# Pairwise products of features: who issues the first tile's second load, and when the second tile's load is issued

## The edit

ACT issues the load of the first tile's remaining 24 features, as the first instruction of its program. SP issues the first load, waits until it has landed, and then issues the load of the second tile. The stores, the work of the other engines and all sizes stay.

```diff
         def _(sp):
             sp.dma_start(W_x_sb[:, 0:1 + FIRST_LOAD, :], W_x).then_inc(x_landed[0][0], 16)
-            for t in range(TILES):
+            sp.wait_ge(x_landed[0][0], 16)
+            for t in range(1, TILES):
                 for n, (start, end) in enumerate(loads[t]):
-                    if (t, n) == (0, 0):
-                        continue
                     sp.dma_start(x_sb[t][:, start:end, :], x_tiles[t, :, start:end, :]).then_inc(x_landed[t][n], 16)
...
                 last.then_inc(xw_copied, 1)
+
+            for n, (start, end) in list(enumerate(loads[0]))[1:]:
+                act.dma_start(x_sb[0][:, start:end, :], x_tiles[0, :, start:end, :]).then_inc(x_landed[0][n], 16)
 
             copy_xT(0)
```

## The program it belongs to

```python
# x: (2048, 32, 64) f32, W: (64, 64) f32
i_idx, j_idx = jnp.triu_indices(32, k=1)        # 496 pairs i < j
xw = jnp.einsum('bfe,ed->bfd', x, W)
y = xw[:, i_idx, :] * x[:, j_idx, :]            # (2048, 496, 64)
```

## The kernel as it stood

| | |
|---|---|
| time, median of 3 runs | 106.11 us (106.06 to 106.14) |
| profiled execution, span of its slowest core (core 0) | 104.0 us |
| spans of the other cores | 102.4 to 103.8 us |
| DVE busy | 70.8 us (68%) |
| PE busy | 24.2 us (23%) |
| ACT busy | 11.6 us (11%) |
| DMA | 34.66 MB, mean 333 GB/s over the span |

### Profiler output for the unedited kernel

How to read it: one execution, slowest core, us unless ns; L and a number is a source line. 1 busy time by engine, 2 the same in 40 slices (tenths; PEclk the granted TensorE clock), 3 DMA queues, 4 the chain that set the end, 5 groups by cost and what they waited for, 6 DMA issues and landing times.

```text
span 104.0 us, 499 instructions; the slowest of 8 cores (102.4 to 104.0 us)
## 1 busy us (share of the span) xinstructions
PE 24.2 (23%) x160; PEld 20.1 (19%) x160; DVE 70.8 (68%) x66; ACT 11.6 (11%) x29; POOL 0.7 (1%) x6
## 2 busy tenths in 40 slices
PE   0289999999920000000000000000000000000000
PEld 0158888888920000000000000000000000000000
DVE  0029999999999999999999999999990000000000
ACT  4133244443320000000000000000000000000000
POOL 2000000000000000000000000000000000000000
DMA  2999999999999999999999999989989999999860
GB/s 47 265 265 369 413 367 357 325 347 360 357 366 351 358 356 357 343 351 340 368 351 375 346 376 358 384 294 384 377 301 400 372 317 356 362 348 362 321 268 13
DMA packets 3170, 34.66 MB, mean 333 GB/s; under 512 B 352, under 2 KB 480, under 8 KB 1888
## 3 DMA queue, kind: packets, MB, share of 16 engines
q1 hardware_dynamic: 3168, 34.64, 95.5%
HBM read 2.13 MB, written 32.51 MB: 333 GB/s over the span
## 4 chain that ended last, share of the span: by engine, by line
DVE 56%; DMA 16%; issue 1%; DVEq 1%; SPq 0%
DVE products L250 56%; DMA out<-products 9%; DMA W_x_sb<-x 6%; DVEq L87 1%; SPq L139 0%
## 5 line engine op out<-in xcount | busy, mean ns | idle before, releaser
L250 DVE TENSOR_TENSOR products<-xw_sb,x_sb 128x1984 f32<-128x1984 f32 (+30 forms) x31 | 35.3, 1214 | 0.0
L250 DVE TENSOR_TENSOR products<-xw_sb,W_x_sb 128x896 f32<-128x896 f32 (+27 forms) x30 | 31.1, 1115 | 0.0
L183 PE MATMUL xw_ps<-W_x_sb,xT_sb 64*128 64x64 f32 x124 | 15.4, 424 | 0.0
L183 PEld LDWEIGHTS xw_ps<-W_x_sb,xT_sb 64*128 64x128 f32 x124 | 13.9, 325 | 2.6 <-issue 2.3
L250 DVE TENSOR_TENSOR products<-xw_first,W_x_sb 128x960 f32<-128x960 f32 (+3 forms) x5 | 4.6, 964 | 7.1 <-PE xw_first L183 5.9
L213 ACT COPY xw_sb<-xw_ps 128x256 f32<-128x256 f32 (+2 forms) x18 | 5.3, 346 | 9.6 <-PE xw_ps L183 9.6
L206 ACT COPY xT_sb<-xT_ps 128x512 f32<-128x512 f32 (+2 forms) x10 | 5.0, 501 | 8.1 <-PE xT_ps L169 8.1
L169 PE MATMUL xT_ps<-identity,W_x_sb 128*128 128x128 f32 x16 | 4.7, 435 | 4.8 <-DMA W_x_sb<-W_x 4.3
L169 PE MATMUL xT_ps<-identity,x_sb 128*128 128x128 f32 x16 | 4.5, 433 | 0.0
L169 PEld LDWEIGHTS xT_ps<-identity,W_x_sb 128*128 128x128 f32 x16 | 2.8, 214 | 5.3 <-issue 4.3
L169 PEld LDWEIGHTS xT_ps<-identity,x_sb 128*128 128x128 f32 x16 | 2.9, 216 | 0.5
## 6 DMA issues: line engine op xcount, KB each, us to landing
out<-products SPq DMA_DIRECT2D x1, 4480.0 KB, 24.2
out<-products SPq DMA_DIRECT2D x1, 4352.0 KB, 25.6
out<-products SPq DMA_DIRECT2D x2, 2112.0 KB, 13.5
out<-products SPq DMA_DIRECT2D x1, 4160.0 KB, 21.0
out<-products SPq DMA_DIRECT2D x1, 2880.0 KB, 18.0
out<-products SPq DMA_DIRECT2D x1, 2368.0 KB, 13.1
out<-products SPq DMA_DIRECT2D x1, 2240.0 KB, 14.7
out<-products SPq DMA_DIRECT2D x1, 1568.0 KB, 9.9
```

Source lines behind the costliest of these rows:

```text
L183: done = nc.tensor.matmul(to, xT_sb[s % 2][rows, m, :], W_sb[rows, :], start=True, stop=True)
L250: last = nc.vector.tensor_tensor(products[:, place:place + n, :], one.to_broadcast([LANES, n, E]), x_sb[t][:, j:j + n, :], ALU.mult)
```

## Timing with the edit

Change in run time: +2.9%.

With the change the kernel takes 109.07 us, median of 4 runs (108.73 to 109.46), against 106.09 us (105.93 to 106.14) before in the same session: 3.0 us or 2.9% slower, ratio 1.0289 with a 95% interval of 1.0238 to 1.0340. The forecast was 106.2 us.

What follows compares the result with a forecast made beforehand. The prediction took the DMA engines, nearly full from 2 us on, to bound the kernel. It added a 0.1 us hole to 106.11 us, with no gain elsewhere, for 106.2 us, between 105.6 and 107.0.

Steps and rivals of the forecast that it cites:

- the DMA engines bound the kernel: Whole kernel: DMA engines nearly full from 2 us; an early vector wait costs nothing by itself, idle DMA moments do.
- the wait is harmless where the first load lands near 4.1 us: Before the second tile's load: landing at 4.1 us, bytes from 5.4 us, before the others end at 6.3; hole 0.
- the landing of the first load beside the rest: Start: sharing engines, the first load moves up to twice 288 KB, landing at 4.1 to 5.3 us; hole likeliest 0.1 us.
- A side case of the forecast: Start: engines alternate row by row, first load lands near 6.5 us, hole about 1.2 us, kernel 107.3 us; slower overall 0.37.
- The second size that failed: Before the second tile's bytes: if the first load lands near 6.5 us, a hole of 1.2 us or so, kernel 107.3 us.
- The forecast's own terms: Start: row-by-row landing near 6.5 us, about 1.3 us from issue to first bytes, both first-tile loads ending near 6.3 us.
- The gain that the forecast held possible: Start: two queues, and second load overlapping stores, exceed 250 GB/s; 10% more saves 0.4 us, kernel 105.7 us; faster 0.29.

## Afterwards

### Why the prediction was wrong

The main cause: the load that ACT issues takes the DMA engines away from SP's small first load, and SP waits for that small load before it asks for anything more. The first load took 6.3 us instead of 3.3 on core 7, the second tile's load was issued at 7.06 us instead of 1.64, and the DMA engines, which set the end of this kernel, moved 24 GB/s from 6 to 9 us instead of 312. From 16 us on they run at the same 355 GB/s in both, so what this core misses at the start is added at its end. Each half of the change was also run by itself. The wait alone, with all loads on SP, took 106.32 us against 106.49, no loss; the move to ACT alone, without the wait, took 108.10 against 106.49, 1.5% slower; both together 109.07 against 106.09, 2.9% slower. In the move alone the late landing makes the first product and with it the first store late, and the engines run out of work from 8.75 to 10.5 us (23 GB/s). A kernel that makes a hole with all three loads on SP's queue and the vector work on time (it waits until the whole first tile has landed before it asks for the second) took 110.58 us against 106.49.

Step by step:

- That the DMA engines bound the kernel, and that what costs is a moment in which they have nothing to move, was right. In the kernel with the hole and timely products these were finished at 77.0 us, against 77.2 on the same core before, and the time still rose by 4 us. Late vector work is harmless only while loads keep the engines busy until the first store; in the move to ACT alone they did not.
- That the wait is harmless where the first load lands near 4.1 us was right: with the wait alone, all loads on SP, the first load landed 2.7 to 3.4 us after its issue, and the kernel's ratio was 0.9996 (0.9960 to 1.0033).
- The step that failed is the landing of the first load beside the rest. The forecast let it move "up to twice its 288 KB before it is complete" and put it at 4.1 to 5.3 us, with a hole of 0.1 us. It landed at 6.1 to 7.0 us, 5.4 to 6.3 us after its issue, hardly ahead of the 768 KB load beside it. The forecast took a fair share by bytes for granted; no row of the kernel before had two queues in flight, so nothing in it bore that out. A side case of the forecast, that the short rows of the small load end only with the long rows of the large one, had the landing about right, and was given no weight in the sum; the 107.3 us forecast for it lie outside the range that was given, which ends at 107.0. What the engines do with the two queues to bring this about stays open. Nor was it tried whether the small load keeps its lead if ACT issues the large one later: here both were issued within 0.01 us of each other, where SP alone had issued them 0.44 us apart.
- The second size that failed is that of the hole even in that case: 1.2 us and 107.3 us were forecast, about 3 us of near standstill were measured on the late cores. The forecast's own terms make it 1.5 (6.5 + 1.3 - 6.3). On the late core of each pair the landing was also later than the 6.5 us assumed, 6.8 to 7.0, and from SP's issue to the first bytes took 1.9 to 2.5 us, where 1.3 had been read off the start of the kernel before. On the cores ahead it took 0.7 to 1.1 us, and their hole was about 1 us, from 6.0 or so to 7.0 or 7.25.
- One term was missing altogether: what comes behind the hole. In the kernel before both cores of a pair read their second tile in the same stretch. Out of the hole one comes first, and the other gets its first bytes late and then reads at 131 to 221 GB/s beside the 326 to 442 of its partner. Between 9 and 14 us that took 730 KB from core 7, nearly as much as the hole's 864 KB. The gap between partners at the end was 2.9 us on average over all runs, 1.0 in the kernel before. With the second tile's load left out it was 0.8, and with the hole moved behind that load (ACT and SP issue all three at once) 1.05. Averaged over all cores the span rose by 1.6 us in this last kernel and by some 2.2 us with the full change; what the full change costs beyond that is one late core in each pair, and the slowest core sets the time.
- The gain that the forecast held possible, two queues running above 250 GB/s, was not there: core 7 moved 168 GB/s on average up to 6 us after the change and 173 before.

The Trainium skill, "DMA: Bandwidth & Descriptors", section "Queues, rings and completion order", says that each DMA engine takes turns between the queues it has work for and drains a whole packet of descriptors from one before it switches. The trace agrees that the small load has to share, 6.3 us beside 6.5 for the large one; whether it is by such packets no run here shows. Cutting the other queue's load into 256 and 512 KB moved the landing by half a microsecond only. The same page, section "Issuing engines are not separate DMA queues", says that issuing from several engines saves only the time of the issue, which these runs bear out as far as the gain goes: ACT's issue took 0.39 us, and the first bytes came between 1.75 and 2.0 us on core 7 with and without it. They show a cost beside it, the lost lead of the small load, 1.5% by the move to ACT alone.

The Trainium skill, "HBM Reference", section "Specifications (TRN2)", says that the two cores of a pair share one memory's bandwidth, so that one alone runs well above its share. That agrees with 442 GB/s on core 6 in a microsecond in which core 7 moved 131, and with 355 each in the long stretch of stores. It does not make the slow stretch a mere sharing out: from 9 to 14 us the pair moved 244 + 407 = 651 GB/s together, against 390 + 405 = 795 before. That the read has to be there for it was shown, by leaving it out; why the pair is slower in sum, and what picks the core that falls behind, was not.

### What to carry to other kernels

Where the DMA engines set the end, look for the moments in which they have nothing queued, above all behind a wait, and count in missed bytes, not in waits of the compute engines. In this kernel the small load that others wait for did best alone at the head of its queue with the bulk behind it on the same queue; the bulk issued beside it on a second queue delayed it by 2.1 to 3.3 us, until the bulk itself was nearly in. A wait that gates further issues is harmless only as long as the bytes already queued outlast the landing, the issue and the time to the first new bytes, here 0.7 to 2.5 us by which core of the pair is ahead. And look at all cores, not at the slowest alone: in the profiled executions the average span rose by 2.3 us and the slowest by 3.6.

### What the runs showed of the hardware

- Two loads issued within 0.01 us of each other from two engines, 288 and 768 KB, landed within 0.3 us of each other; on one queue, with the small one first, they landed 2.8 to 4.1 us apart.
- From a DMA issue to its first bytes took 1.0 to 1.3 us at the start of the kernel on core 7. Out of the hole it took 0.7 to 1.1 us on the core ahead in each pair and 1.9 to 2.5 us on the one behind, whose partner was reading by then.
- A delay of less than 1 us between the two cores of a pair grew to as much as 4.5 us at the end, with one 1 MB read behind the hole (5.0 us to landing on core 6, ahead, and 7.1 on core 7, behind; 6.5 and 8.4 on the partners 7 and 6 in the kernel with the hole and the products on time). A delay of 0.10 us in that kernel went with 1.9 us at the end.
- The DMA engines can be shown busy and be slow: 0.82 busy with 205 GB/s in one microsecond of core 7, 0.87 with 326 in the same one of core 6. Where a share is near full, the GB/s column has to be read beside it.
